# Cross-attention and mixture-of-experts block: softmax sums inverted in transposed form, LayerNorm rows moved to ScalarE, place one-hots rearranged

## The chip, the cores and the metric

The kernel runs on one core of a Trainium2 chip. The metric is the device time of one execution in microseconds (us). The engines are named as the profile names them: PE (TensorE matmuls) with PEld (its weight loads), DVE (VectorE), ACT (ScalarE), POOL (GpSimd) and SP (SyncE, which here only issues DMAs).

## The reference

The input x has 4 batches of 1024 tokens with 256 features; the context has 77 rows in each batch. The block is

```
x = x + attention(layernorm(x), ctx)        # 16 heads of 16, softmax over the 77 context rows
x = x + experts(layernorm(x))               # 8 experts, two per token, hidden size 1024
```

Attention is the usual one: q = LN(x) Wq + bq, k and v from the context, softmax(q k^T / 4) v, then Wo and bo. For the experts, `softmax(x Wg)` gives each token its two best experts and their gates; `dest = expert * cap + rank` with cap = 1076 gives each token its place in the expert's table (tokens past the capacity are dropped); the rows of each expert go through W1, gelu and W2 and are added back to their tokens, weighted by the gates.

## The kernel before

**Tiling.** The 4096 tokens are cut into 8 chunks of 512 (4 tiles of 128). Attention, routing and the place table are worked off in a software pipeline of steps k = -2 to 8 (`steps`). In step k, chunk k goes through scores, exp and values; chunk a = k+1 goes through its query projection, its score maxima and the stacking of its queries by DMA; chunk a+1 gets its LayerNorm (`xn`); and chunk j = k-1 is finished: division by the softmax sums, Wo, residual, second LayerNorm (`row`), gate logits, top two, places. The flags `ln_on`, `a_on`, `b_on`, `f_on` switch these four parts; steps 2 to 5 have all of them, step 6 has no LayerNorm, step 7 only scores and finishing, step 8 only finishing. After step 8 the experts run: 24 groups of 360 rows gathered by POOL with indirect DMAs, two matmul layers on PE, and an indirect DMA that adds the result to the output.

**Order.** Every engine has its own program, written out by hand, and the engines meet at semaphores that count up (`after(n)` is the count to wait for). Nothing is reordered: a wait holds all that stands behind it on its engine. Within a step PE, ACT and SP walk through 12 score tiles t = 0 to 11; constants such as `T_Q = 1`, `T_SPREAD = 2`, `T_WO = 3`, `T_X2T = 8`, `T_EX = 10`, `T_POS = 11` say at which t a piece of another chunk is put in.

**The division by the sums.** The values matmul (L529) has extra columns of ones, so its PSUM bank holds, under 64 rows of results, the softmax sums of 4 heads, each repeated on 8 partitions. ACT copies them to `dt` (L694) and the results to `ou` (L696). DVE inverts all of `dt`, 128 partitions by 512 tokens, at the start of the next step (L786, tile `rd`); PE spreads the inverses over the 16 rows of each head with a 0/1 matrix (L607, "the spread", two matmuls of four passes in all, into banks 0 and 1); DVE multiplies (`ot`, L800); PE applies Wo (L614). In step 1, DVE first waits for DMAs that store keys (`keys_kept`), because `rd` lies where the keys lay.

**The first LayerNorm.** DVE takes the statistics (L761, L768), POOL adds epsilon and raises to -1/2 (L1029, L1032), DVE writes the four normalised tiles `xn` (L853, subtract the mean, multiply by the root), PE transposes them (L670), ACT copies the transposed rows to `xT` (L741), and PE projects the queries (L595) at t = 1 of the next step; ACT then writes `qh` (L718) and DVE `ql` (L793).

**The place table.** DVE (`route`) splits each place into a tile number `hi` and an offset `lo`. DVE writes 8 one-hot tiles `hi_hot` (L953: equal to the tile number, times the token's number), POOL 8 one-hot tiles `lo_hot` (L1022), and PE multiplies the two (`pe_table`, L557, at t = 8 of the next step; for the last chunk after step 8). The experts' first gather waits for the finished table.

**The last step.** With no scores left, PE keeps itself busy with matmuls on constants (`pe_busy`, L565, each two passes): five before the spread, four before the transposes, one before the ranks, five before the last table, eight after it. DVE puts the low part of the first expert's weights (`low`, parts 1 and 3: `w1l` and `w2l`, L1203) into waits of this step, after ACT has written their high part at the end of step 7 (`high_first`, L1184 and L1185). POOL adds the bias to the residual (L999), clears `xin` (L1295) and takes the root for the second LayerNorm.

Of the kernel before, what the change touches and what calls it, by code (L numbers as in the profile page):

```python
# [61 lines left out]
T_TABLE = 8  # L62

# [15 lines left out]
C_SEL = C_TRI + P  # L79
C_BLK = C_SEL + 2 * P  # L80
# [11 lines left out]
def constants(np):  # L92
# [3 lines left out]
    for g in range(NG):  # L96
        for hl in range(GH):
            at = C_SEL + (g // 2) * P + 64 * (g % 2) + HD * hl
            c[32 * g + 8 * hl, at:at + HD] = 1
# [20 lines left out]
COUNTS = """xn_stats xn_mv xn_ve xn_rs xn_ready xt_psum xt_ready q_psum q_hi q_lo max_psum max_read negmax  # L120
# [35 lines left out]
def attention_and_experts(nc, ctx, whole, passed, banks, rows,  # L156
# [54 lines left out]
    with ExitStack() as attention:  # L211
# [10 lines left out]
        rs = brief("rs", [P, SUB], F32)  # L222
        xn = brief("xn", [P, SUB, D], F32)
# [19 lines left out]
    c_names = """tables ctx wk bias ident cst wq rest small k v kf kh kl vf fill kbh kbl hot ones_set  # L243
# [6 lines left out]
    rd = late("rd", [P, CH], F32)  # L250
# [21 lines left out]
    with ExitStack() as main:  # L272
# [294 lines left out]
        def pe_busy_first(pe):  # L567

            pe.wait_ge(cs["tables_clear"], 2)
            zeros = lo_hot[:].rearrange("p c t -> p (c t)")  # L570
            for _ in range(11):
                pe.matmul(banks[7][:], zeros[:, 0:P], zeros[:, 0:512], start=True, stop=True)

        def pe_step(pe, k, u, n, ln_on, a_on, b_on, f_on):
# [4 lines left out]
            for t in range(NT):  # L579
# [8 lines left out]
                if a_on and t == T_Q:  # L588
# [91 lines left out]
        def _(pe):  # L680
# [3 lines left out]
            pe_busy(pe, 5)  # L684
# [5 lines left out]
        def act_group(act, k, g):  # L690

            act.wait_ge(s["pv_tile"], after(NT * k + 3 * g + 3))
            act.wait_ge(s["rd_ready"], after(k))
# [3 lines left out]
               .then_inc(s["ou_ready"], 1)  # L697

        def act_step(act, k, u, n, ln_on, a_on, b_on, f_on):
            a, j, v = k + 1, k - 1, 1 - u  # L700
            for t in range(NT):
# [8 lines left out]
                if a_on and t == T_Q:  # L710
# [9 lines left out]
                    if not b_on:  # L720
# [57 lines left out]
        def dve_step(dve, k, u, n, ln_on, a_on, b_on, f_on):  # L778
            a, j, v = k + 1, k - 1, 1 - u
            if f_on:  # L780
                dve.wait_ge(s["dt_ready"], after(NG * (j + 1)))
# [3 lines left out]
                dve.wait_ge(s["rb_psum"], after(2 * j))  # L785
# [107 lines left out]
        def route(dve, j, v):  # L893
# [50 lines left out]
            dve.wait_ge(s["hi_hot"], after(TOPK * SUB * j))  # L944
# [6 lines left out]
            for r in range(TOPK):  # L951
                for i in range(SUB):
# [393 lines left out]
```

## Time and profile before

| what | value |
|---|---|
| median of 3 runs | 777.09 us (773.75 to 778.42) |
| profiled execution, whole time | 775.43 us |
| its span, first to last instruction | 773.6 us |
| mean granted TensorE clock | 0.968 of 2.4 GHz |
| PE busy | 717.9 us (93%) |
| PEld busy | 581.8 us (75%) |
| DVE busy | 452.2 us (58%) |
| ACT busy | 348.9 us (45%) |
| POOL busy | 375.2 us (48%) |

The whole time is 1.8 us above the span: that is what lies before the first and after the last instruction. A busy PE is not a PE at its peak, since the ends of matmuls are modelled; a wait is better read from when the next weight load starts. The attention steps end at 342.5 us; the rest of the span is the experts.

### The profile page before, as it was taken

The numbers are of one execution on the slowest core, as the hardware profiler recorded it, in microseconds if no ns is written. First come the engines' busy times: TensorE is split into PE (matmuls) and PEld (weight loads), VectorE is DVE, ScalarE is ACT, GpSimd is POOL, SyncE is SP. The second block draws the span as 40 slices with busy tenths as digits, with TensorE's granted clock in tenths as the row PEclk, the third lists the DMA queues.
The fourth block names the chain that finished last, engine by engine and source line by source line (L and its number), as shares of the span: only waits on it lengthen the run. The fifth ranks groups of instructions, "written<-read, shape, count | busy, mean of one in ns | idle before, by whom it ended". The sixth has DMA issues, their size and how long they took to land.

```text
span 773.6 us, 12224 instructions
## 1 busy us (share of the span) xinstructions
PE 717.9 (93%) x4223; PEld 581.8 (75%) x4223; DVE 452.2 (58%) x1157; ACT 348.9 (45%) x668; POOL 375.2 (48%) x365
## 2 busy tenths in 40 slices
PE   7786999999999988889999999999999999999993
PEld 3342555555565544549999999999999999999993
DVE  4783787888878757624735535447455365374431
ACT  2144344463544544115555455555455454555551
POOL 2430141323413054061766774757757668576643
PEclk9899999999999999789999999999999999999997
DMA  5676646737564553131342621512415325122222
GB/s 167 153 198 201 151 114 153 197 97 195 160 150 111 141 184 101 50 120 57 66 128 25 157 45 26 156 16 45 138 26 146 60 24 167 30 40 40 44 28 25
DMA packets 55910, 79.93 MB, mean 103 GB/s; under 512 B 20875, under 2 KB 45509, under 8 KB 53681
## 3 DMA queue, kind: packets, MB, share of 16 engines
q1 hardware_dynamic: 40057, 59.79, 26.8%
q0 software_dynamic: 14784, 17.47, 13.7%
q10 hardware_dynamic: 1008, 1.90, 1.0%
q8 instruction: 33, 0.54, 0.3%
q14 instruction: 28, 0.23, 0.1%
HBM read 40.56 MB, written 20.05 MB: 78 GB/s over the span
## 4 chain that ended last, share of the span: by engine, by line
PE 36%; POOL 12%; issue 8%; DVE 3%; ACT 1%; DMA 0%; POOLq 0%; DVEq 0%; ACTq 0%
PE bank L1136 18%; PE bank L1120 16%; POOL out L1286 5%; POOL xin L1261 4%; POOL b2g L1277 2%; DVE ys L1222 2%; PE bank L1104 1%; DVE hl L1232 0%; DMA xin<-rows,near 0%; PE bank L632 0%; POOL xr L999 0%; PE bank L565 0%; POOL xin L1295 0%; ACT hh L1177 0%; DVE hi_hot L953 0%
## 5 line engine op out<-in xcount | busy, mean ns | idle before, releaser
L1232 DVE TENSOR_TENSOR hl<-hf,hh 128x360 fp32r<-128x360 f32 x192 | 115.1, 605 | 193.1 <-ACT hf L1177 193.0
L1177 ACT ACTIVATE hh<-bank,b1s 128x360 fp32r<-128x360 f32 x192 | 107.8, 561 | 194.3 <-issue 102.1
L1286 POOL DMA_INDIRECT out<-ys,near x72 | 132.2, 1837 | 129.3 <-DVE ys L1222 114.6
L1136 PE MATMUL bank<-w2h,hh 128*120 128x256 f32 x576 | 162.5, 282 | 3.9 <-DVE ys L1222 3.5
L1136 PE MATMUL bank<-w2h,hl 128*120 128x256 f32 x576 | 161.9, 281 | 0.0
L1136 PE MATMUL bank<-w2l,hh 128*120 128x256 f32 x576 | 161.9, 281 | 0.0
L1136 PEld LDWEIGHTS bank<-w2h,hh 128*120 128x120 f32 x576 | 104.6, 182 | 6.5 <-issue 5.4
L1261 POOL DMA_INDIRECT xin<-rows,near x72 | 93.9, 1305 | 29.9 <-issue 22.9
L706 ACT ACTIVATE pr<-bank 102x512 f32<-102x512 f32 (+1 forms) x96 | 56.0, 593 | 113.7 <-PE bank L516 113.4
L1177 ACT ACTIVATE hf<-bank,b1s 128x360 f32<-128x360 f32 x192 | 106.3, 553 | 0.0
L1136 PEld LDWEIGHTS bank<-w2l,hh 128*120 128x120 f32 x576 | 104.7, 182 | 0.0
L1136 PEld LDWEIGHTS bank<-w2h,hl 128*120 128x120 f32 x576 | 104.7, 182 | 0.0
L529 PE MATMUL bank<-pr,vst 102*128 102x512 f32 (+1 forms) x192 | 100.9, 614 | 0.0
L1120 PE MATMUL bank<-xh,w1h 128*128 128x360 f32 x384 | 97.4, 335 | 1.3 <-DVE xl L1209 1.3
L1120 PE MATMUL bank<-xh,w1l 128*128 128x360 f32 x384 | 95.0, 329 | 0.0
L1120 PE MATMUL bank<-xl,w1h 128*128 128x360 f32 x384 | 94.7, 328 | 0.0
L1022 POOL TENSOR_SCALAR lo_hot<-cc,lo 128x120 bf16<-128x120 f32 x64 | 37.5, 602 | 66.3 <-DVE lo L948 66.3
L1120 PEld LDWEIGHTS bank<-xl,w1h 128*128 128x128 f32 x384 | 68.3, 189 | 0.0
L1120 PEld LDWEIGHTS bank<-xh,w1l 128*128 128x128 f32 x384 | 68.2, 190 | 0.0
L1029 POOL TENSOR_SCALAR ve<-mv 128x4 f32<-128x4 f32 x16 | 3.6, 226 | 128.3 <-issue 128.3
L516 PE MATMUL bank<-qs,kst 98*102 98x512 f32 (+1 forms) x96 | 60.4, 643 | 5.0 <-DMA qs<-nmt 3.5
L1120 PEld LDWEIGHTS bank<-xh,w1h 128*128 128x128 f32 x384 | 60.9, 190 | 1.5 <-DVE xl L1209 1.5
(132 smaller groups left out, 1011.2 us busy)
## 6 DMA issues: line engine op xcount, KB each, us to landing
qs<-qh SPq DMA_DIRECT2D x90, 128.0 KB
w1raw<-w SPq DMA_DIRECT2D x8, 1024.0 KB, 4.8
w2raw<-w SPq DMA_DIRECT2D x8, 1024.0 KB, 7.3
qs<-ql SPq DMA_DIRECT2D x45, 128.0 KB
rows<-row SPq DMA_DIRECT2D x8, 528.0 KB, 3.4
xt<-x SPq DMA_DIRECT2D x8, 512.0 KB, 6.3
xr<-x SPq DMA_DIRECT2D x8, 512.0 KB, 5.2
out<-x SPq DMA_DIRECT2D x8, 512.0 KB, 3.2
```

The source lines that it names most:

```text
L516: pe.matmul(SC[t % 2][0:TL[t % 3], :], kst[:, t, 0:TL[t % 3]], qs[:, u, 2 * (t % 6) + t // 6, :], start=True, stop=True).then_inc(s["sc_ps ...
L529: pe.matmul(PV[g % 2][:], vst[0:w, t, :], pr[0:w, t % NP, :], start=(t % 3 == 0), stop=(t % 3 == 2))\
L706: act.activation(pr[0:w, t % NP, :], SC[t % 2][0:w, :], ACT.Exp, scale=SCALE)\
L1022: pool.tensor_scalar(lo_hot[:, c, :], cc[:, C_LO:C_LO + TT], lo[:, c:c + 1], None, ALU.is_equal)\
L1120: mm = pe.matmul(o, w_[eo][:, kc, P * m:P * m + P], x_[:, x0, kc, 0:n], start=(k == 0), stop=(k == 5))
L1136: mm = pe.matmul(YB[t][0:TT, 0:D], h_[:, m % NH, TT * t:TT * t + TT], w_[eo][:, m, :], start=first, stop=final)
L1177: act.activation(h_[:, m % NH, 0:n], HB[at % 3][:, 0:n], ACT.Gelu_apprx_tanh, bias=b1s[:, e, m:m + 1]).then_inc(s[ready], 1)
L1222: dve.scalar_tensor_tensor(out=ys[0:TT, y0, t, :], in0=YB[t][0:TT, 0:D], scalar=gate_of(e, c, t), in1=b2g[0:TT, y0, t, :], op0=ALU.mult, o ...
L1232: dve.tensor_tensor(hl[:, m % NH, 0:n], hf[:, m % NH, 0:n], hh[:, m % NH, 0:n], ALU.subtract)\
L1261: pool.indirect_dma_start(xin[c][0:TT, t, :], None, rows[:, :], bass.IndirectOffsetOnAxis(ap=near[eo][:, 3 * c + t:3 * c + t + 1].bitcast( ...
L1277: pool.tensor_tensor(b2g[0:TT, y0, t, :], b2r[0:TT, e, :], gate_of(e, c, t).to_broadcast([TT, D]), ALU.mult).then_inc(s["b2g_ready"], 1)
L1286: pool.indirect_dma_start(out[:, :], bass.IndirectOffsetOnAxis(ap=near[eo][:, 3 * c + t:3 * c + t + 1].bitcast(U32), axis=0), ys[0:TT, y0, ...
```

## The change

It has four parts.

1. **Sums.** PE first transposes `dt` (`pe_sums`: four 128x128 transposes into bank 0, between the two halves of the query projection, or at t = 1 in steps without one). DVE inverts only one of each 8 equal columns, 64 elements per partition instead of 512. ACT widens the inverses by copying each 16 times (`rde`, two copies of 512 elements, at t = 1 behind the two `qh`). PE transposes `rde` back (eight transposes into banks 0 and 1) in place of the spread. The 0/1 matrix leaves the constants (256 columns of 128 rows).
2. **LayerNorm rows.** `xn` is written by ACT at t = 10, ahead of `ex` there, as scale times x plus bias. POOL makes the bias with two more operations (`ng`, `nb`).
3. **One-hots.** `hi_hot` becomes one operation of 576 elements, and the token's number goes into `lo_hot`. For the last chunk POOL makes three of the eight `lo_hot` tiles and DVE the other five.
4. **Last step.** DVE's `low` part 1 moves from before `ot` to behind it; `pe_busy` before the spread goes from 5 to 4 and before the last table from 5 to 3. One semaphore of the start (`kbl`) is split in two.

```
+        def pe_sums(pe, j):
+            pe.wait_ge(s["dt_ready"], after(NG * (j + 1)))
+            pe.wait_ge(s["over"], after(j))
+            for i in range(SUB):
+                mm = pe.transpose(banks[0][:, P * i:P * i + P], dt[:, P * i:P * i + P], ident)
+            mm.then_inc(s["dtt_psum"], 1)
...
                         mm.then_inc(s["q_psum"], 1)
+                        if f_on and m == 0:
+                            pe_sums(pe, j)
+                if f_on and not a_on and t == T_Q:
+                    pe_sums(pe, j)
                 if f_on and t == T_SPREAD:
                     if not b_on:
-                        pe_busy(pe, 5)
-                    pe.wait_ge(s["rd_ready"], after(j + 1))
-                    pe.wait_ge(s["over"], after(j))
+                        pe_busy(pe, 4)
...
                     for m in range(2):
-                        pe.matmul(banks[m][:], cc[:, C_SEL + P * m:C_SEL + P * m + P], rd[:], start=True, stop=True)\
-                          .then_inc(s["rb_psum"], 1)
+                        pe.wait_ge(s["rde_ready"], after(2 * j + m + 1))
+                        for i in range(SUB):
+                            mm = pe.transpose(banks[m][:, P * i:P * i + P], rde[:, i, P * m:P * m + P], ident)
+                        mm.then_inc(s["rb_psum"], 1)
...
             steps(pe, pe_step)
-            pe_busy(pe, 5)
+            pe_busy(pe, 3)
             pe_table(pe, NCH)
...
+        def act_normalize(act, c):
+            act.wait_ge(s["xn_nb"], after(c + 1))
+            act.wait_ge(s["xt_psum"], after(KC * c))
+            for i in range(SUB):
+                act.activation(xn[:, i, :], xt[:, i, :], ACT.Identity, bias=nb[:, i:i + 1],
+                               scale=rs[:, i:i + 1]).then_inc(s["xn_ready"], 1)
...
+                if f_on and t == T_Q:
+                    act.wait_ge(s["rd_ready"], after(j + 1))
+                    act.wait_ge(s["rb_psum"], after(2 * j))
+                    for m in range(2):
+                        act.activation(rde[:, :, P * m:P * m + P].rearrange("p i (h w) -> p i h w", w=HD),
+                                       rd[:, :, 8 * m:8 * m + 8].rearrange("p i (h w) -> p i h w", w=1)
+                                       .to_broadcast([P, SUB, 8, HD]), ACT.Copy).then_inc(s["rde_ready"], 1)
...
+                if ln_on and t == T_XN:
+                    act_normalize(act, a + 1)
...
             if f_on:
-                dve.wait_ge(s["dt_ready"], after(NG * (j + 1)))
+                dve.wait_ge(s["dtt_psum"], after(j + 1))
...
-                dve.reciprocal(rd[:], dt[:]).then_inc(s["rd_ready"], 1)
-            if k == NCH:
-                ffn["low"](dve, 1)
+                dve.reciprocal(rd[:], banks[0][:].rearrange("p (i h r) -> p i h r", i=SUB, r=8)[:, :, :, 0])\
+                   .then_inc(s["rd_ready"], 1)
...
                     dve.tensor_tensor(ot[:, m, :], banks[m][:], ou[:, m, :], ALU.mult).then_inc(s["ot_ready"], 1)
+            if k == NCH:
+                ffn["low"](dve, 1)
...
-            for r in range(TOPK):
-                for i in range(SUB):
-                    dve.tensor_scalar(hi_hot[:, SUB * r + i, :], cc[:, C_HI:C_HI + NTILES],
...
+            dve.tensor_tensor(hi_hot[:], bcast(cc[:, C_HI:C_HI + NTILES].rearrange("p (a n) -> p a n", a=1),
+                                               [P, TOPK * SUB, NTILES]),
+                              bcast(hi[:].rearrange("p (c a) -> p c a", a=1), [P, TOPK * SUB, NTILES]),
+                              ALU.is_equal).then_inc(s["hi_hot"], 1)
+            dve.wait_ge(s["lo_ready"], after(j + 1))
+            for c in range(LAST_LO if j == NCH - 1 else TOPK * SUB, TOPK * SUB):
+                dve.tensor_scalar(lo_hot[:, c, :], cc[:, C_LO:C_LO + TT], lo[:, c:c + 1],
+                                  cc[:, C_W + c % 2:C_W + c % 2 + 1], ALU.is_equal, ALU.mult).then_inc(s["lo_half"], 1)
...
-                for c in range(TOPK * SUB):
-                    pool.tensor_scalar(lo_hot[:, c, :], cc[:, C_LO:C_LO + TT], lo[:, c:c + 1], None, ALU.is_equal)\
+                for c in range(TOPK * SUB if k < NCH else LAST_LO):
+                    pool.tensor_scalar(lo_hot[:, c, :], cc[:, C_LO:C_LO + TT], lo[:, c:c + 1],
+                                       cc[:, C_W + c % 2:C_W + c % 2 + 1], ALU.is_equal, ALU.mult)\
...
+            if name == "xn":
+                pool.tensor_scalar(ng[:], moments[:, :, 0], -1.0, None, ALU.mult).then_inc(s["xn_ng"], 1)
+                pool.wait_ge(s["xn_rs"], after(c + 1))
+                pool.wait_ge(s["xn_ng"], after(c + 1))
+                pool.tensor_tensor(nb[:], ng[:], root[:], ALU.mult).then_inc(s["xn_nb"], 1)
```

The table's matmul waits for one `hi_hot` count per chunk, and for the last chunk for five `lo_half` and three `lo_hot`.

## Rows read from the trace of the kernel before

**Rows 1.** Stretches: steps 4, 5, experts: length, engines' busy time, clock, DMA
```profile
171.10:204.25 33.15, 31.61 (x139) 18.40 (x138) 27.02 (x97) 15.59 (x28) 9.72 (x13) 1.00 0.58 146
204.25:238.80 34.55, 33.16 (x139) 18.98 (x138) 28.03 (x103) 15.70 (x28) 9.68 (x14) 0.95 0.60 158
342.50:773.60 431.10, 413.37 (x3024) 410.41 (x3024) 211.44 (x340) 213.64 (x432) 270.72 (x219) 0.99 0.32 71
```

**Rows 2.** Waits, whole span: us in total, times, longest us
```profile
PEld bank L544 <- DVE mx L774: 31.9, 86, 0.9
PE bank L607 <- DVE rd L786: 10.1, 6, 5.6
```

**Rows 3.** Groups by line: shapes, count, busy us, mean ns of one, idle before
```profile
L786 DVE RECIPROCAL rd<-dt 128x512 f32<-128x512 f32 x8 | 26.7, 3342 | 11.1 <-issue 11.1
L906 DVE RECIPROCAL gate<-den 128x4 f32<-128x4 f32 x8 | 1.4, 175 | 0.0
L729 ACT ACTIVATE x2t<-bank 128x512 f32<-128x512 f32 x16 | 8.7, 594 | 21.2 <-PE bank L625 21.2
L1165 ACT ACTIVATE xh<-bank 128x360 fp32r<-128x360 f32 x48 | 20.0, 469 | 21.1 <-PE bank L1104 21.1
L853 DVE TENSOR_SCALAR xn<-xt,mv,rs 128x256 f32<-128x256 f32 x32 | 11.0, 407 | 4.8 <-POOL rs L1032 4.8
L971 DVE TENSOR_TENSOR table<-table,flagged 120x144 f32<-120x144 f32 x9 | 2.8, 308 | 0.0
```

**Rows 4.** Timeline, from step 2 to step 3: start, length, idle before
```profile
134.59 0.20 ACT L736 ACTIVATE ex<-dif 128x4 f32<-128x4 f32 x1 [0.46 <-DVE dif L876]
...
135.62 1.10 PEld L670 LDWEIGHTS bank<-cc,xn 128*128 128x128 f32 x8
...
136.96 1.09 ACT L741 ACTIVATE xT<-bank 128x512 f32<-128x512 f32 x2 [0.45 <-PE bank L670]
...
138.76 0.42 PEld L595 LDWEIGHTS bank<-xT,wq 128*128 128x128 f32 x2
...
142.62 0.69 ACT L718 ACTIVATE qh<-bank,bc 128x512 fp32r<-128x512 f32 x1 [0.94 <-PE bank L595]
...
144.18 1.98 PE L607 MATMUL bank<-rd,cc 128*128 128x512 f32 x4 [0.50 <-DVE rd L786]
...
145.44 1.45 DVE L800 TENSOR_TENSOR ot<-bank,ou 128x512 f32<-128x512 f32 x2
```

**Rows 5.** Timeline of step 1: inverse and spread
```profile
72.77 3.35 DVE L786 RECIPROCAL rd<-dt 128x512 f32<-128x512 f32 x1 [11.08 <-issue]
...
76.18 3.42 PE L607 MATMUL bank<-rd,cc 128*128 128x512 f32 x4 [5.64 <-DVE rd L786]
```

**Rows 6.** Timeline of step 7: inverse and spread
```profile
272.40 3.34 DVE L786 RECIPROCAL rd<-dt 128x512 f32<-128x512 f32 x1
...
275.79 2.56 PE L607 MATMUL bank<-rd,cc 128*128 128x512 f32 x4 [2.03 <-DVE rd L786]
```

**Rows 7.** Timeline of step 8: inverse to output projection
```profile
301.10 1.89 ACT L1185 ACTIVATE w2h<-w2raw 128x2048 fp32r<-128x2048 f32 x1
...
302.92 2.34 POOL L999 TENSOR_TENSOR xr<-xr,bo_row 128x1024 f32<-128x1024 f32 x1
...
303.17 4.23 DVE L1203 TENSOR_TENSOR w1l<-w1raw,w1h 128x2048 fp32r<-128x2048 f32 x1
...
307.33 1.27 DVE L800 TENSOR_TENSOR ot<-bank,ou 128x512 f32<-128x512 f32 x2
...
308.06 5.26 PE L614 MATMUL bank<-wo,ot 128*128 128x256 f32 x16 [2.77 <-DVE ot L800]
```

**Rows 8.** Timeline of step 8: the last one-hots and the filler before the table
```profile
326.07 7.32 PE L565 MATMUL bank<-cc 128*128 128x512 f32 x10
...
327.97 2.07 DVE L953 TENSOR_SCALAR hi_hot<-cc,hi 128x72 bf16<-128x72 f32 x8
...
328.29 4.70 POOL L1022 TENSOR_SCALAR lo_hot<-cc,lo 128x120 bf16<-128x120 f32 x8 [10.82 <-DVE lo L948]
```

More of the change, by code:

```diff
@@ L62 @@
 T_TABLE = 8
+T_XN = 10
+LAST_LO = 3
 def segments():
@@ L78 @@
 C_TRI = C_ID + P
-C_SEL = C_TRI + P
-C_BLK = C_SEL + 2 * P
+C_BLK = C_TRI + P
 C_ON = C_BLK + 8 * S
@@ L95, in constants @@
     c[:, C_TRI:C_TRI + P] = np.triu(np.ones((P, P)), 1)
[L96 to L99, printed above, removed]
     for h in range(8):
@@ L222, in attention_and_experts @@
         rs = brief("rs", [P, SUB], F32)
+        nb = brief("nb", [P, SUB], F32)
+        ng = brief("ng", [P, SUB], F32)
         xn = brief("xn", [P, SUB, D], F32)
@@ L242, in attention_and_experts @@
             kbl = psb("kbl", [P, B, 2, 8 * S], F32R)
-    c_names = """tables ctx wk bias ident cst wq rest small k v kf kh kl vf fill kbh kbl hot ones_set
+    c_names = """tables ctx wk bias ident cst wq rest small k v kf kh kl vf fill kbh kbl kbl_rest hot ones_set
         k_first k_first_low v_first diag kept kept_low tables_clear base_set""".split()
@@ L249, in attention_and_experts @@
     xr = late("xr", [P, SUB, D], F32)
-    rd = late("rd", [P, CH], F32)
+    rd = late("rd", [P, SUB, H], F32)
+    rde = late("rde", [P, SUB, D], F32)
     ot = late("ot", [P, 2, CH], F32)
@@ L396, in dve_context_rest @@
                 for m in range(2):
-                    diagonal(dve, kbl, kl, b, m, cs["kbl"])
+                    diagonal(dve, kbl, kl, b, m, cs["kbl_rest"])
             dve.memset(ones[:], 1.0).then_inc(cs["small"], 1)
@@ L550, in pe_table @@
             pe.wait_ge(cs["tables_clear"], 2)
-            pe.wait_ge(s["hi_hot"], after(TOPK * SUB * j))
-            pe.wait_ge(s["lo_hot"], after(TOPK * SUB * j))
+            pe.wait_ge(s["hi_hot"], after(j))
+            if j == NCH:
+                pe.wait_ge(s["lo_half"], TOPK * SUB - LAST_LO)
+                pe.wait_ge(s["lo_hot"], TOPK * SUB * (j - 1) + LAST_LO)
+            else:
+                pe.wait_ge(s["lo_hot"], after(TOPK * SUB * j))
             pe.wait_ge(s["tab_sum"], after(j))
@@ L692, in act_group @@
             act.wait_ge(s["pv_tile"], after(NT * k + 3 * g + 3))
-            act.wait_ge(s["rd_ready"], after(k))
+            act.wait_ge(s["dtt_psum"], after(k))
             act.activation(dt[32 * g:32 * g + 32, :], PV[g % 2][64:96, :], ACT.Copy).then_inc(s["dt_ready"], 1)
@@ L784, in dve_step @@
                     dve.wait_ge(s["kbm_loaded"], 16)
-                dve.wait_ge(s["rb_psum"], after(2 * j))
-                dve.reciprocal(rd[:], dt[:]).then_inc(s["rd_ready"], 1)
-            if k == NCH:
-                ffn["low"](dve, 1)
+                dve.wait_ge(s["rde_ready"], after(2 * j))
+                dve.reciprocal(rd[:], banks[0][:].rearrange("p (i h r) -> p i h r", i=SUB, r=8)[:, :, :, 0])\
+                   .then_inc(s["rd_ready"], 1)
             if a_on:
@@ L943, in route @@
             dve.wait_ge(s["shifted_ready"], after(j + 1))
-            dve.wait_ge(s["hi_hot"], after(TOPK * SUB * j))
+            dve.wait_ge(s["hi_hot"], after(j))
             dve.tensor_scalar(hi[:], shifted[:], -ROUND, None, ALU.add).then_inc(s["hi_ready"], 1)
@@ L950, in route @@
             dve.wait_ge(s["tab_psum"], after(j + 1))
-            for r in range(TOPK):
-                for i in range(SUB):
-                    dve.tensor_scalar(hi_hot[:, SUB * r + i, :], cc[:, C_HI:C_HI + NTILES],
-                                      hi[:, SUB * r + i:SUB * r + i + 1], cc[:, C_W + i % 2:C_W + i % 2 + 1],
-                                      ALU.is_equal, ALU.mult).then_inc(s["hi_hot"], 1)
+            dve.tensor_tensor(hi_hot[:], bcast(cc[:, C_HI:C_HI + NTILES].rearrange("p (a n) -> p a n", a=1),
[6 more added lines that the diff above has]
+                                  cc[:, C_W + c % 2:C_W + c % 2 + 1], ALU.is_equal, ALU.mult).then_inc(s["lo_half"], 1)
         def add_table(dve, j):
@@ L1014, in pool_step @@
                 elif not b_on:
-                    pool.wait_ge(cs["kbl"], 2 * B)
+                    pool.wait_ge(cs["kbl_rest"], 2 * (B - 1))
                     keep_keys(pool, 32, kbl, cs["kept_low"])
```

6 lines of the change are left out of this document (1 added, 5 removed).

## The prediction

> **What bounds the kernel now.** I read the view of the stretches first, one step at a time: its columns are the length, the busy time of PE, PEld, DVE, ACT and POOL (each with its count), the granted clock, and the DMA share and rate. A full step takes 33 us with PE busy for 31.6, and the experts take 431.1 us with PE busy for 413.4 [rows 1]. The change touches no instruction of the experts, so I cost that stage at nothing; what is at stake lies ahead of it. DVE is busy for 27 us of a step, so it is not full: work taken from it is worth only what PE waits for. That is the second view, the waits: PE waited for the inverse in six of eight steps, 10.1 us in all and 5.6 at most [rows 2]. The timelines of single steps then show how unlike these waits are: half a microsecond in step 3 [rows 4], 5.64 in step 1 [rows 5], 2.03 in step 7 [rows 6]. In step 8 the wait behind it is longer: PE stands 2.77 us before the output projection, because DVE works on expert weights ahead of `ot` [rows 7]. I therefore cost the change by steps, not by DVE's saved time.
>
> **Prices.** Inverse: 512 elements take 3.34 us and 4 take 0.175 [rows 3], so 64 take about 0.55 on the straight line between; the bounds are 0.18 and 3.34. A transpose issues every 0.14 us (eight in 1.10 [rows 4]). ACT's copy of 512 columns takes 0.59 [rows 3], two in a row 1.09 [rows 4]; the two widening copies read each element 16 times, which no row shows, so 1.1 is my value, between 1.0 and twice that. ACT's `xn` row: 360 columns take 0.47 and 512 take 0.59 [rows 3], hence 0.38 for 256; a bias read per partition adds 0.1 (`qh`, 0.69 against 0.59 [rows 3, 4]), and I take the same for the scale: 0.58 each, 2.0 us for four that overlap by 0.1, as the pair of copies does, bounds 1.2 and 2.8. The Trainium skill's "ScalarE: Activation LUTs", section "What ACT_TABLE_LOAD costs", puts about 0.093 us on each per-partition operand; no row here has two, and by it the four would also take 2.0. `hi_hot` in one operation: 144 elements take 0.31 [rows 3], and at 1 ns for each further one 576 take 0.76, bounds 0.3 and the 2.07 of the eight it replaces [rows 8].
>
> **Full steps (2 to 6).** In step 3 the last weight load of the query projection starts at 141.56, the seventh 0.4 us apart after the pair at 138.76 [rows 4]. Four transposes ahead of it push it, and with it the second `qh`, back by 0.56: `qh` runs from 143.18 to 143.87. The inverse lies beside that (PE's transposes end near 141.3, DVE needs 0.55) and is ready long before. ACT then widens until 144.9; PE's last four transposes follow, and their result can be read 0.25 after the last load, as `xT` follows the transposes of `xn` [rows 4]: 145.8. The old spread ended at 146.16 [rows 4]. So the new path, which hangs on PE and ACT instead of DVE, is 0.3 us shorter where PE waited for the inverse, in steps 3 to 5, and about 0.5 longer in steps 2 and 6, where it did not. PE's own work stays: twelve transposes are 1.7 us, the spread's issue was four passes of 0.42 [rows 4]. The 2.8 us off the inverse, the 1.3 off `hi_hot` and the four `xn` of 0.34 to 0.41 thus become idle time of DVE.
>
> At t = 10 ACT gets 2.0 us of `xn` ahead of `ex`, the last exp and two copies; behind these waits `xT`. It ended at 138.05, and the projection began at 138.76 [rows 4], so 0.7 of slack. ACT also stood idle there for 0.46 before `ex` and 0.45 before `xT` [rows 4]. 2.0 less 0.1 of overlap, 0.9 of idle time and 0.7 of slack leaves 0.3: the projection starts that much later, in four steps. Sum for steps 2 to 6: 3 x 0.3 gained, 2 x 0.5 and 4 x 0.3 lost, about 1.3 us lost; bounds 3.5 lost (0.7 from each of five steps) and 0.5 gained (no delay of the projection). POOL's two new operations on 4 elements lie beside ACT's exps; `lo_hot` with one more factor hides there too, as POOL is busy for under 10 us of a step [rows 1]; without that cover each tile would hold up the next residual.
>
> **Step 1.** DVE starts at 72.77 in either kernel, as the wait for the stored keys does not move [rows 5]. The inverse ends at 73.3 instead of 76.1, ACT widens until 74.5 and PE's transposes are through by 75.4. The old spread, on the slow clock (3.42 us against 1.98 in step 3 [rows 4, 5]), ended at 79.60. Of the 4.2 I take 4.0, since the residual, which SP loads behind the same keys, is then only just in time; 2.6 if the slow clock falls on the transposes and the projection behind them as well (1.4 for a slow stretch, below).
>
> **Step 7.** No projection lies here. The inverse starts about when it did, 272.4, but ends at 272.7; the two first exps of the step are over by then, ACT widens until 273.9, and PE is through by 274.7. The old spread ended at 278.35 and was slowed in part, 2.56 us against 1.98 [rows 4, 6]. Gain 3.6, and 0.4 for the slow clock that reached the projection behind it: 4.0, bounds 2.6 (a slow stretch stays) and 4.4. From there PE runs without waits to the end of the step, so the gain stays.
>
> **Step 8, spread.** Here ACT has the two large weight copies ahead of the widening: the second ends at 302.99 [rows 7]. Widening runs to 304.1, transposes to about 304.8, and `ot` (1.27 to 1.45 [rows 4, 7]) to 305.8. The old `ot` ended at 308.60 [rows 7], since `w1l` stood ahead of it: 2.8 gained. `w1l` now follows, and must be over before the residual add, which needs half the projection: 305.8 + 1.7 + 0.4 = 307.9. In the trace `w1l` took 4.23 us, from 303.17, with POOL's residual add running from 302.92 to 305.26 [rows 7]. If that add held it, 2.1 us went to waiting and it now takes 2.1 to 2.3 and ends at 308.1; if anything on POOL would, 4.2 and 310.0. By the Trainium skill's "SBUF — State Buffer", section "Who interferes with whom", a DVE operation with two SBUF inputs is held by POOL operations that read SBUF and not by ones that only write it, and what POOL then runs is a fill; by that rule it is 308.1, and the lengths in the trace agree. The projection took 5.26 us with the wait and a slow clock ahead of it [rows 7], where 16 passes at step 3's pace take 3.4; the new one follows a busy PE. I take 0.6 for that: 3.4 gained, bounds 2.8 and 3.9.
>
> **Step 8, table.** The last table waited for POOL: eight tiles from 328.29 to 332.99, and for PE's filler, ten passes of 0.73 until 333.39 [rows 8]. New: three tiles on POOL, 1.8 us; on DVE one `hi_hot`, 0.76, and five tiles of about 0.27 (eight smaller ones took 2.07 [rows 8]), 2.1 together; six passes of filler, 4.4. All end near 330.5: 2.3 gained, bounds 1.5 and 2.9. Everything from table to first gather follows.
>
> **Start.** The first `xn` lies bare: ACT's rows are 0.17 longer each than DVE's, and POOL's two operations come ahead of them. 0.3 lost, bounds 0 and 0.7. The shorter constants and the split semaphore I cost at nothing, as DMAs on the same queue (bound: 0.5 either way) cover them.
>
> **Sum.** 4.0 + 4.0 + 3.4 + 2.3 - 1.3 - 0.3 = 12.1 us off the profiled execution's 775.43 (span 773.6 and 1.8 around it) gives 763.3. That execution lies 1.7 below the median of the runs, 777.09 (773.75 to 778.42), so for the median I say 765.0.
>
> **Rivals.** (a) The bare stretches pay only their lower bounds, and ACT's queue costs its upper one: 2.6 + 2.6 + 2.8 + 1.5 - 3.5 - 0.7 = 5.3, which gives 771.8, within 1%. For it: the slow clock comes after waits of PE that don't vanish wholly. Against: the waits shrink to under 3 us. Chance 0.19. (b) DVE sets the pace of full steps after all: PE waits 31.9 us for its score maxima in small pieces [rows 2], and if 2.8 us of DVE time came back in each of five steps, 14 more would go: 751. Against it: the maxima stand behind `ot`, and `ot` waits for PE in either kernel. Chance 0.07. (c) Slower: PE's clock. Twelve transposes per chunk replace four long passes; if they don't hold the full clock, each chunk gets up to two more stretches at 1.2 GHz, one at the spread and one at the next chunk's projection. One costs 1.4 us (step 5 at 0.95 against step 4 at 1.00 [rows 1]), so 16 cost 22.4 and give 787; it decides from nine on, and from 15 the kernel is over 1% slower. Against it: step 4 has sixteen transposes already and a mean clock of 1.00 [rows 1]. The Trainium skill's "TensorE: Matmul & The Clock Gate", Part 4, says that the full clock does not engage for transposes; the 0.14 us pitch [rows 4] speaks against it inside busy steps. Chance 0.06.
>
> **Numbers.** The forecast has the other 0.68; its own range is 760 to 769. The range 757 to 773 takes in (a), the bounds of the forecast and one stretch of slow clock more or less; it leaves out (b), (c) and the tails, under 2 in 10. A change of 1%, 7.8 us, is about what a measurement tells from none. Faster: most of the forecast (0.64), (b) and a little of (a), 0.73. Same: the rest of both, 0.22. Slower 0.05.
>
> **What would show it.** In the trace after: the inverse at 0.4 to 0.7 us; in step 1 the transposes of `rde` within 2 us of the inverse's start; no wait of PE for `rd` above 2 us; full steps of 32 to 34 us as before, with DVE busy 5 us less (27 to 22); `xT` later after the last exp; the first gather about 12 us earlier. If full steps shorten by 2 us or more, (b) holds; if the clock of full steps falls below 0.95, (c). I am wrong most easily in ACT: widening copies of 1 us each, or an `xn` that waits for POOL, would take 1 us from every full step.

## The result and the profile after

The changed kernel takes 765.99 us (765.01 to 769.24 in four runs), against 776.53 us (773.75 to 778.42) for the kernel before: a ratio of 0.9872, with a 95% interval of 0.9836 to 0.9908. The forecast was 765.0. A total that near says little by itself, so I go through the parts.

The page of the changed kernel, busy time of the engines and TensorE's granted clock in 40 slices:

```profile
span 764.6 us, 12340 instructions
PE 713.3 (93%) x4281; PEld 582.5 (76%) x4281; DVE 411.3 (54%) x1074; ACT 371.5 (49%) x716; POOL 390.9 (51%) x376
PEclk9799999999999999799999999999999999999997
```

DVE has lost 41 us of work (452.2 before), ACT has gained 23, PE has lost 5. The span is 9.0 us shorter (773.6 before). So 32 of DVE's 41 us became idle time.

The stretches of the changed kernel, with the columns of [rows 1]. Each begins at the weight load of a step's first scores; the lines are steps 1, 3, 4, steps 7 and 8 together, and the experts:

```profile
68.05:103.11 35.06, 32.64 (x145) 19.47 (x146) 20.62 (x82) 16.60 (x31) 5.33 (x7) 0.95 0.60 160
...
135.73:171.86 36.13, 32.88 (x148) 20.00 (x147) 22.02 (x87) 18.30 (x35) 11.77 (x15) 0.95 0.57 150
171.86:204.43 32.57, 31.30 (x148) 18.83 (x147) 21.76 (x87) 18.28 (x35) 11.82 (x15) 1.00 0.58 149
...
271.51:334.81 63.30, 55.55 (x234) 31.98 (x233) 33.19 (x131) 22.25 (x36) 31.11 (x36) 0.92 0.37 115
334.81:764.00 429.19, 411.85 (x3024) 408.89 (x3024) 211.16 (x340) 213.69 (x432) 271.78 (x219) 0.99 0.32 71
```

Set beside the same stretches of the kernel before, cut in the same way, the two profiled executions differ by:

| stretch | before, us | after, us | gained | forecast |
|---|---|---|---|---|
| up to step 1's first scores | 65.31 | 68.05 | -2.7 | -0.3 |
| step 1 | 40.58 | 35.06 | +5.5 | +4.0 |
| steps 2 to 6 | 164.03 | 168.40 | -4.4 | -1.3 |
| steps 7 and 8 | 72.59 | 63.30 | +9.3 | +9.7 |
| experts | 431.09 | 429.79 | +1.3 | 0 |
| span | 773.6 | 764.6 | +9.0 | +12.1 |

The gain lies in the three bare places that were named for it. What is short of the forecast was lost mainly in two places that were not: the start, and step 3 of the five full ones (36.13 us, 32.98 before). Step 6 is 2.0 us longer in this trace too, at a mean clock of 0.95; in the other traces it is 31.46 to 31.53, so most of that belongs to this execution. DVE falls from 27 to 22 us of a full step, and step 4 is only 0.6 us shorter for the whole change (32.57, with 33.15 before [rows 1]).

Step 1 after the change, from the timeline (start, length, idle time ahead of it), which answers [rows 5]:

```profile
75.47 0.56 DVE L819 RECIPROCAL rd<-bank 128x64 f32<-128x64 f32 x1 [16.22 <-issue]
76.07 1.15 ACT L753 ACTIVATE rde<-rd 128x512 f32<-128x512 f32 x2 [1.04 <-DVE rd L819]
76.84 1.08 PE L623 MATMUL bank<-cc,rde 128*128 128x128 f32 x8 [1.44 <-ACT rde L753]
77.60 1.29 DVE L832 TENSOR_TENSOR ot<-bank,ou 128x512 f32<-128x512 f32 x2 [0.34 <-PE bank L623]
```

From the start of the inverse to the end of PE's last transpose it is 2.45 us (77.92 - 75.47); before, from the inverse to the end of the spread, 6.83 (79.60 - 72.77). PE's wait of 5.64 us is one of 1.44.

The last step after the change, from the timeline, which answers [rows 7, 8]:

```profile
296.82 0.56 DVE L819 RECIPROCAL rd<-bank 128x64 f32<-128x64 f32 x1 [0.74 <-issue]
300.25 1.13 ACT L753 ACTIVATE rde<-rd 128x512 f32<-128x512 f32 x2
301.77 1.29 DVE L832 TENSOR_TENSOR ot<-bank,ou 128x512 f32<-128x512 f32 x2 [4.40 <-PE bank L623]
301.95 2.36 POOL L1031 TENSOR_TENSOR xr<-xr,bo_row 128x1024 f32<-128x1024 f32 x1
302.98 3.48 DVE L1241 TENSOR_TENSOR w1l<-w1raw,w1h 128x2048 fp32r<-128x2048 f32 x1
304.25 2.15 POOL L1333 MEMSET xin<- 120x792 f32 x3
306.38 1.41 DVE L847 TENSOR_TENSOR x<-bank,xr 128x256 f32<-128x256 f32 x4
322.15 0.75 DVE L980 TENSOR_TENSOR hi_hot<-cc,hi 128x576 bf16<-128x576 f32 x1
322.47 2.75 POOL L1054 TENSOR_SCALAR lo_hot<-cc,lo 128x120 bf16<-128x120 f32 x3 [11.32 <-DVE lo L977]
322.82 1.39 DVE L986 TENSOR_SCALAR lo_hot<-cc,lo 128x120 bf16<-128x120 f32 x5
325.48 0.60 PE L561 MATMUL bank<-hi_hot,lo_hot 128*120 128x72 bf16 x8 [0.43 <-POOL lo_hot L1054]
```

`ot` now waits 4.40 us for PE, whose transposes wait for ACT (`rde` at 300.25, behind the two weight copies): PE's two waits for DVE, 0.99 us before the spread and 2.77 before the output projection [rows 7], have become one of 0.85 us for ACT before the transposes. Counted from step 7's first scores, `ot` ends 31.55 us in (303.06 - 271.51), where it ended 38.68 in (308.60 - 269.92).

### The profile page after: what moved, and what is told of

It reads as the page before. It is cut to its first block, busy times and chain, and to the rows that moved or that the text cites. A ratio compares the mean times of both kernels' runs of the same rounds, so it can differ in the third digit from the quotient of the medians.

```text
span 764.6 us, 12340 instructions
## 1 busy us (share of the span) xinstructions
PE 713.3 (93%) x4281; PEld 582.5 (76%) x4281; DVE 411.3 (54%) x1074; ACT 371.5 (49%) x716; POOL 390.9 (51%) x376
## 4 chain that ended last, share of the span: by engine, by line
PE 36%; POOL 12%; issue 7%; DVE 3%; ACT 1%; DMA 0%; POOLq 0%; DVEq 0%; ACTq 0%
PE bank L1174 18%; PE bank L1158 16%; POOL out L1324 5%; POOL xin L1299 4%; POOL b2g L1315 2%; DVE ys L1260 2%; PE bank L1142 1%; DVE hl L1270 0%; PE bank L648 0%; DMA xin<-rows,near 0%; POOL xr L1031 0%; POOL xin L1333 0%; ACT hh L1215 0%; POOL lo_hot L1054 0%; POOL near L1291 0%
## 5 line engine op out<-in xcount | busy, mean ns | idle before, releaser
L1299 POOL DMA_INDIRECT xin<-rows,near x72 | 94.4, 1311 | 29.9 <-issue 22.9
L1054 POOL TENSOR_SCALAR lo_hot<-cc,lo 128x120 bf16<-128x120 f32 x59 | 47.1, 813 | 64.1 <-DVE lo L977 64.1
L807 DVE TENSOR_REDUCE mx<-bank 128x4 f32<-128x308 f32 x128 | 54.3, 470 | 13.4 <-PE bank L544 11.9
```

Source lines behind the costliest of these rows:

```text
L807: dve.tensor_reduce(mx[:, i, GH * g:GH * g + GH], MAXB[a == 0][c % len(MAXB[a == 0])][:, 0:GROWS].rearrange("p (h s) -> p h s", h=GH), AX_ ...
L1054: pool.tensor_scalar(lo_hot[:, c, :], cc[:, C_LO:C_LO + TT], lo[:, c:c + 1], cc[:, C_W + c % 2:C_W + c % 2 + 1], ALU.is_equal, ALU.mult)\
L1299: pool.indirect_dma_start(xin[c][0:TT, t, :], None, rows[:, :], bass.IndirectOffsetOnAxis(ap=near[eo][:, 3 * c + t:3 * c + t + 1].bitcast( ...
```

## The experiments

The lengths of the stretches in all kernels, each from its own trace (the first column up to step 1's first scores; steps 7 and 8 together):

| kernel | start | 1 | 2 | 3 | 4 | 5 | 6 | 7+8 |
|---|---|---|---|---|---|---|---|---|
| before | 65.31 | 40.58 | 32.20 | 32.98 | 33.18 | 34.56 | 31.11 | 72.59 |
| after | 68.05 | 35.06 | 32.62 | 36.13 | 32.57 | 33.95 | 33.13 | 63.30 |
| after_again | 69.00 | 37.25 | 32.63 | 35.85 | 32.58 | 32.54 | 31.53 | 62.22 |
| start | 67.31 | 34.13 | 32.63 | 35.93 | 32.59 | 34.03 | 31.47 | 62.17 |
| xn_dve | 65.10 | 35.98 | 32.55 | 36.66 | 32.54 | 33.98 | 31.46 | 63.78 |
| tail_old | 69.04 | 35.99 | 32.62 | 36.48 | 32.58 | 33.99 | 31.46 | 65.38 |
| sums_only | 65.94 | 35.92 | 32.53 | 36.79 | 32.74 | 32.78 | 31.46 | 66.98 |
| kbm_early | 68.63 | 34.75 | 32.61 | 32.61 | 32.58 | 32.51 | 31.51 | 63.52 |
| hold | 67.92 | 34.43 | 32.61 | 34.82 | 33.95 | 32.50 | 31.51 | 63.54 |
| best | 65.93 | 35.98 | 32.53 | 32.54 | 32.55 | 32.55 | 31.46 | 63.03 |

Where a full step differs by about 1.4 us between kernels (step 5: 32.5 or 34.0), the mean granted clock is 0.95 in the longer one and 1.00 in the other. The first four experiments below were timed together, beside a kernel before of 774.94 us (771.99 to 778.16), the last four beside one of 776.21 (771.65 to 779.87).

**The changed kernel again (after_again).** No edit.

> The changed kernel once more, as the measure for the others of this call. Both theories: 764 to 768 us, first gather about 8 us earlier than in the kernel before, steps 1, 7 and 8 together some 13 us shorter, and the start (up to the first scores of step 1) about 2.7 us longer. If the start's loss and the wait of PE for the keys' DMA in step 3 (2 us) were chance, they are gone here.

Measured 766.7 us (764.04 to 768.34), ratio 0.9885 (0.9857 to 0.9914). Step 3 is long in it too (35.85) and the start is late (69.00): the two losses belong to the kernel, not to one execution. Step 6 is 31.53 here and step 1 37.25, at a mean clock of 0.91: those two differ between executions of one kernel. The first gather starts 9.0 us earlier than before, and 7.8 in the first trace, where about 12 were forecast.

**The start (start).** DVE holds the key products until POOL has the bias of `xn`:

```
 def dve_context_rest(dve):
+    dve.wait_ge(s["xn_nb"], after(2))
     for b in range(1, B):
```

> The changed kernel, with one more wait: in step -1 DVE begins its key products only after POOL has written the LayerNorm bias of chunk 1. Theory A (with xn gone from DVE, DVE runs its key products, two SBUF inputs each, beside POOL's root, and holds POOL up): POOL's four operations take about 2 us there instead of 3.4, the xn rows of chunk 1 start 1.5 to 2.5 us earlier, the first scores of step 1 come 1.5 to 2.5 us earlier, and the whole is 1.5 to 2.5 us below the changed kernel. Rival B (the start is late because ACT's rows are longer and stand behind others on ACT): POOL's operations keep their lengths, and the whole is equal within 0.5 us or later.

Measured 764.15 us (762.58 to 765.46), ratio 0.9861 (0.9834 to 0.9887): 2.5 us below the changed kernel timed beside it, with intervals that overlap. Step 1 begins at 67.31, 0.7 and 1.7 us sooner than in the two traces of the changed kernel, where Theory A said 1.5 to 2.5. The timeline of the changed kernel at this place:

```profile
34.04 0.18 DVE L801 BATCH_NORM_AGGREGATE mv<-st 128x2 f32<-128x6 f32 x1 [0.18 <-issue]
34.14 4.32 DVE L278 TENSOR_TENSOR kbh<-kh,cc 128x616 fp32r<-128x616 f32 x6
34.43 0.57 POOL L1062 TENSOR_SCALAR ve<-mv 128x4 f32<-128x4 f32 x1 [9.13 <-issue]
35.09 1.44 POOL L1065 TENSOR_TENSOR rs<-ve,half 128x4 f32<-128x4 f32 x1
36.62 0.52 POOL L1067 TENSOR_SCALAR ng<-mv 128x4 f32<-128x4 f32 x1
37.28 0.53 POOL L1070 TENSOR_TENSOR nb<-ng,rs 128x4 f32<-128x4 f32 x1
37.85 2.07 ACT L720 ACTIVATE xn<-xt,nb,rs 128x256 f32<-128x256 f32 x4 [4.03 <-POOL nb L1070]
```

and of the experiment:

```profile
35.46 0.22 POOL L1063 TENSOR_SCALAR ve<-mv 128x4 f32<-128x4 f32 x1 [9.50 <-issue]
35.77 1.05 POOL L1066 TENSOR_TENSOR rs<-ve,half 128x4 f32<-128x4 f32 x1
36.90 0.25 POOL L1068 TENSOR_SCALAR ng<-mv 128x4 f32<-128x4 f32 x1
37.30 0.20 POOL L1071 TENSOR_TENSOR nb<-ng,rs 128x4 f32<-128x4 f32 x1
37.53 4.35 DVE L278 TENSOR_TENSOR kbh<-kh,cc 128x616 fp32r<-128x616 f32 x6 [2.28 <-POOL nb L1071]
```

Four operations on four elements each take 3.4 us (34.43 to 37.81) beside DVE's products of two SBUF inputs, and 2.0 (35.46 to 37.50) without them; each one has the length that the same kind has elsewhere (`ve` 0.23 and `rs` 1.04 in step 8). Before, DVE wrote `xn` itself, stood waiting for the root, and so kept away from POOL while POOL worked; freed from `xn`, it began the products just then. From the end of the statistics (`mv`) to the end of the four rows it is 5.7 us in the five kernels with `xn` on ACT and no wait added, 4.36 here, and 2.98 in the four with `xn` on DVE. So the share of this collision is 1.3 to 1.4 us. That POOL has four operations in a row instead of two (0.7 us more), and ACT's rows take 2.07 us where DVE's four took 1.38, is the rest. The rows of chunk 0, earlier in the start, end 1.3 to 2.0 us later too, and 1 to 2 us are caught up again before step 1: the three shares are those of one chunk, not a sum that gives the start. The Trainium skill's "SBUF — State Buffer", section "Who interferes with whom", says that a DVE instruction with two SBUF inputs contends with GpSimd instructions that read SBUF; the trace agrees, with 0.57 against 0.22 us for the first of the four.

**LayerNorm rows back on DVE (xn_dve).** Part 2 alone is undone:

```
 # ACT, t = T_XN
-    act_normalize(act, a + 1)
 # DVE, end of the step
+    for i in range(SUB):
+        dve.tensor_scalar(xn[:, i, :], xt[:, i, :], mv[:, i, 0:1], rs[:, i:i + 1],
+                          ALU.subtract, ALU.mult).then_inc(s["xn_ready"], 1)
 # POOL: ng and nb are left out
```

> The changed kernel with the first LayerNorm's rows back on DVE at their old place (and POOL's two operations for the bias left out). Theory A (DVE's relief pays nothing, ACT's rows cost at the start and 0.3 us in each of four full steps): 2.5 to 4 us below the changed kernel, 762 to 764 us; the query projection of full steps starts about 0.3 us sooner after the step's first scores. Rival B (work taken off DVE shortens the full steps, 1.4 us in each of steps 1 to 5): 5 to 7 us above the changed kernel, about 772.

Measured 765.36 us (761.05 to 769.64), ratio 0.9868 (0.983 to 0.9905): not to be told from the changed kernel; neither theory's time came out (762 to 764, about 772). The start is the old one again (65.10), and full steps with DVE's `xn` (32.54 and 32.55) are 0.1 us shorter than with ACT's (32.57 to 32.63). Over the traces, the kernels with `xn` on ACT and no wait added reach step 1 at 67.92 to 69.04, those with `xn` on DVE at 65.10 to 65.94: by the traces part 2 costs about 3 us at the start and pays for them in no stretch; the whole times are too close to show it.

**The tail of the kernel before (tail_old).** `w1l` ahead of `ot`, all eight last `lo_hot` on POOL, PE's filler 5 and 5 again:

```
-LAST_LO = 3
+LAST_LO = 8
...
     dve.reciprocal(rd[:], ...)
+if k == NCH:
+    ffn["low"](dve, 1)
```

> The changed kernel with the last step as before: DVE's w1l ahead of ot, all eight last lo_hot tiles on POOL, five fillers before the spread and five before the last table. Theory A as predicted (the spread's part of step 8 is worth 3.4 us, the table's 2.3): 5 to 6 us above the changed kernel. Rival B (with a short inverse w1l falls into DVE's wait for ACT's copies and costs nothing ahead of ot, so that only the table's part is lost): 2 to 3 us above it.

Measured 770.72 us (764.82 to 773.01), ratio 0.9925 (0.9886 to 0.9964), 4.0 us above the changed kernel timed beside it, between the two theories. The timeline of step 8 in this kernel:

```profile
297.68 0.56 DVE L818 RECIPROCAL rd<-bank 128x64 f32<-128x64 f32 x1 [0.76 <-issue]
299.44 2.29 DVE L1240 TENSOR_TENSOR w1l<-w1raw,w1h 128x2048 fp32r<-128x2048 f32 x1 [1.20 <-ACT w1h L1221]
302.63 1.29 DVE L833 TENSOR_TENSOR ot<-bank,ou 128x512 f32<-128x512 f32 x2 [0.90 <-PE bank L622]
306.95 1.42 DVE L846 TENSOR_TENSOR x<-bank,xr 128x256 f32<-128x256 f32 x4 [3.03 <-POOL xr L1030]
321.26 0.75 DVE L979 TENSOR_TENSOR hi_hot<-cc,hi 128x576 bf16<-128x576 f32 x1
321.58 6.32 POOL L1053 TENSOR_SCALAR lo_hot<-cc,lo 128x120 bf16<-128x120 f32 x8 [9.85 <-DVE lo L976]
328.95 0.31 DVE L995 SCALAR_TENSOR_TENSOR flagged<-bank,base 120x144 f32<-120x144 f32 x1 [6.94 <-issue]
```

`w1l` starts at 299.44, is over at 301.73, and `ot` still waits 0.90 us for PE: once the inverse is short, `w1l` ahead of `ot` costs nothing. The residual `x` starts 34.79 us after step 7's first scores here (306.95 - 272.16) and 34.87 in the changed kernel (306.38 - 271.51); there it waited for `w1l`, here it waits for POOL's `xr`. What this kernel loses in the last steps is the table: from the start of `lo` to the first weight load of the table's matmul 6.95 us, against 3.39 in the changed kernel and 5.33 before. It is worse than before because `lo_hot` now has a second factor: 6.32 us for eight, 4.70 before [rows 8].

**Part 1 alone (sums_only).** The kernel before with the division in the new form. Two small pieces of the other parts stay in: the split semaphore of the start, and the token's number in `lo_hot`; `hi_hot` has eight operations again:

```
-LAST_LO = 3
+LAST_LO = 8
...
-dve.tensor_tensor(hi_hot[:], bcast(...), bcast(...), ALU.is_equal)
+for c in range(TOPK * SUB):
+    dve.tensor_scalar(hi_hot[:, c, :], cc[:, C_HI:C_HI + NTILES], hi[:, c:c + 1], 1.0, ALU.is_equal, ALU.mult)
... # xn on DVE as in xn_dve, the tail as in tail_old
```

> The kernel before with the first part of the change alone (sums inverted in transposed form, widened by ACT); LayerNorm rows, one-hots, w1l and fillers as before. Theory A (all of the gain of steps 1, 7 and of the spread in step 8 is the short inverse): steps 7 and 8 together some 7 us shorter than before, step 1 3 to 6 us shorter, step 3 3 us longer for the keys' DMA; 766 to 770 us. Rival B (the parts need one another: without the relief of DVE the chain over ACT gives back in each full step what the inverse saves): 772 us or more.

Measured 766.55 us (763.85 to 769.4), ratio 0.9881 (0.9831 to 0.993): the whole gain of the change, within what can be told. Parts 2 to 4 come to about nothing: against this kernel the shared table gives 3.5 us at the end (3.39 us from `lo` to its matmul, 6.89 in this kernel) and the start takes 2 to 3 back. Of the 3.5 us, 1.6 only make good the second factor that `lo_hot` keeps here (5.33 before); this is also why steps 7 and 8 are 5.6 us shorter than before and not the 7 expected.

**The keys' load earlier (kbm_early).** In every kernel with the new division step 3 was 2.9 to 3.8 us longer than before. PE's timeline in step 3 of the changed kernel:

```profile
142.05 1.09 PE L623 MATMUL bank<-cc,rde 128*128 128x128 f32 x8 [0.29 <-ACT rde L753]
142.89 0.48 PE L516 MATMUL bank<-qs,kst 98*104 98x512 f32 x1
145.34 0.55 PE L544 MATMUL bank<-kbm,qh 128*128 128x308 f32 x2 [1.97 <-DMA kbm<-k_diag]
147.19 5.09 PE L630 MATMUL bank<-wo,ot 128*128 128x256 f32 x16
```

and what follows it, by stretches:

```profile
146.80:150.20 3.40, 3.40 (x10) 2.74 (x10) 0.96 (x2) 0.00 (x0) 0.00 (x0) 0.50 0.92 212
```

The division is through and PE stands 1.97 us for a DMA, the next batch's keys for the score maxima (`kbm`, read by L544); 1.5 us after the wait the granted clock is at its lower level, 1.2 GHz (0.50), for 3.4 us, and the output projection takes 5.09 us instead of 3.6 (3.62 in step 7). The same is seen in all six kernels in which PE waits 1.74 to 2.69 us at this place: a stretch of 3.4 us at 1.2 GHz begins 0.0 to 1.7 us after the wait. The experiment issues this load a step earlier, behind the maxima that free the tile:

```
-if a_on and b_on and u == 1 and n > 0:
-    sp.wait_ge(s["max_psum"], after(SUB * NG * a))
-    sp.dma_start(kbm[:]..., k_diag[n + 1])
...
+if k in (2, 4):
+    sp.wait_ge(s["max_psum"], after(SUB * NG * (a + 1)))
+    sp.dma_start(kbm[:]..., k_diag[n + 1])
```

> The changed kernel with one DMA moved: the keys for the score maxima of the next batch (kbm) are loaded in steps 2 and 4, behind the negated maxima, instead of at the head of steps 3 and 5. Theory A (the changed kernel's step 3 is 3.3 us longer than before because PE waits 2 us for this DMA and then runs a stretch at half the clock): step 3 takes 32 to 33 us instead of 36, and the whole is 2.5 to 4 us below the changed kernel, 762 to 764 us. Rival B (step 3 is long for another reason, and the wait would be followed by DVE's anyway): within 1 us of the changed kernel.

Measured 762.32 us (760.28 to 763.41), ratio 0.9824 (0.9788 to 0.9859). The stretch of its step 3:

```profile
135.99:168.60 32.61, 31.30 (x148) 18.83 (x147) 21.82 (x87) 18.31 (x35) 11.78 (x15) 1.00 0.57 147
```

Step 3 is 32.61 us, as steps 2 and 4, the wait is gone, and the granted clock is 1.00 in all five full steps. So the wait for the load was the cause of step 3's loss, and the slow stretch followed from the wait. PE does the same twelve transposes per division here.

**Queries held until the keys have landed (hold).** Why is the load late? Before, it took 6.5 us from its issue in step 3; in the changed kernel 8.3, in after_again 8.2, in sums_only 8.8. SP begins to stack the new queries 6.47 us after step 3's first scores, where it was 7.28 before, so these transfers now lie on the load's last part. The experiment lets SP wait for the load before it stacks:

```
     sp.wait_ge(s["sc_psum"], after(NT * k))
+    if b_on and u == 1 and n > 0:
+        sp.wait_ge(s["kbm_loaded"], 16 * (n + 1))
```

> The changed kernel, in which SP starts to stack the queries of steps 3 and 5 only after kbm has landed. Theory A (kbm is late in step 3 because the queries, ready sooner with the short inverse, are sent while it is on its way): it lands about 6.5 us after its issue, as in the kernel before, not 8.3, and PE's wait for it falls from 2.0 to below 0.5 us. Rival B (the queries do not slow it): it lands after 8.1 to 8.7 us again, and PE waits as long.

Measured 764.73 us (764.42 and 765.05 in two runs), ratio 0.9857 (0.9801 to 0.9912). From PE's timeline in its step 3:

```profile
143.61 0.55 PE L546 MATMUL bank<-kbm,qh 128*128 128x308 f32 x2 [1.00 <-DMA kbm<-k_diag]
```

The load takes 7.4 us, PE waits 1.00 us instead of 1.97, and step 3 is 34.82. Neither theory's figures came out; by this trace the queries' transfers are about half of the delay. The other half is there before any query is sent: `xt`, the load issued just ahead of this one, lands 7.0 us after its issue here and 6.9 to 7.2 in step 3 of all kernels with the new division, where it took 6.1 before. Why, and why step 5's load takes 6.3 to 6.5 us in the same kernels, stays open. Step 3 is 2.2 us longer than in kbm_early, and 1.0 of it is the wait; no slow stretch follows this wait, and the one that goes with the rest begins 28.5 us into the step.

**Put together (best).** xn_dve, kbm_early and `w1l` ahead of `ot`; the shared last table and its shorter filler stay.

> The changed kernel with kbm loaded early, the first LayerNorm's rows back on DVE, and w1l ahead of ot again. Theory A (rows on ACT cost some 2 to 3 us at the start and 0.1 in each full step, w1l ahead of ot is free, step 3 loses its wait): 759 to 762 us. Rival B (these losses overlap, or the clock takes them back): 763 to 766.

Measured 759.83 us (758.0 to 764.2), ratio 0.9804 (0.9765 to 0.9843), faster than the kernel before. The changed kernel was not timed beside it; its ratios were 0.9872 and 0.9885, and the interval of the second (0.9857 to 0.9914) lies above this one. Its stretches up to step 1 and of steps 3, 7 and 8:

```profile
38.72:65.93 27.21, 23.73 (x72) 11.83 (x73) 17.91 (x46) 14.87 (x26) 7.85 (x14) 0.94 0.77 197
134.44:166.98 32.54, 31.38 (x147) 18.86 (x146) 22.91 (x90) 16.63 (x30) 11.32 (x13) 1.00 0.58 148
263.54:326.57 63.03, 53.98 (x234) 31.21 (x232) 32.40 (x132) 22.25 (x36) 32.91 (x36) 0.95 0.37 115
```

The old start, no long step and the short end are in one kernel. Against kbm_early, timed beside it, the intervals overlap.

## Why the prediction was right, and where it was wrong

**Prices.** From nearest rows they came out well, with two exceptions:

| operation | forecast, us | measured, us |
|---|---|---|
| inverse of 64 elements | 0.55 | 0.56 |
| two widening copies | 1.1 | 1.13 to 1.15 |
| four `xn` rows on ACT | 2.0 | 2.07 |
| `hi_hot` in one operation | 0.76 | 0.75 |
| five `lo_hot` on DVE | 1.35 | 1.39 |
| three `lo_hot` on POOL | 1.8 | 2.75 |
| `w1l` behind `ot` | 2.1 to 2.3 | 3.48 |

The added factor on POOL's `lo_hot` was costed at nothing and took 0.2 us each (median 0.77 us, 0.58 before); the first of the last three took 1.17, and ran beside DVE's `hi_hot`, which now has two SBUF inputs. For `w1l` I had POOL's add over before it starts; since step 7 was shorter as well, DVE came to `w1l` at 302.98, while the add ran until 304.31. Alone `w1l` takes 2.29 us (tail_old), so it lost 1.2 to 1.33 us of overlap, and none to the fill that ran behind the add until 306.40. This agrees with the rule of the Trainium skill that the prediction names ("SBUF — State Buffer", section "Who interferes with whom"); what failed was the time at which the two meet.

**Step 1: mechanism right, size left to the clock.** The path from inverse to transposes shrank by 4.4 us, where I had 4.0 to 4.2. The stretch gained 5.5 in this trace, beyond the bound of 4.2, and 3.3 in after_again, inside it. What differs is the clock: the mean of this step was 0.92 before, and is 0.95 and 0.91 in the two traces. The bound left out that a stretch at the lower clock could go. The statement that DVE starts at 72.77 in either kernel was wrong: the inverse starts at 75.47, since the whole start is 2.7 later. Counted from the step's first scores it hardly moved (7.4 us in, 7.5 before).

**Steps 7 and 8: right in sum, with one wrong reason.** 9.3 us against 9.7. `ot` ended 7.1 us earlier, counted from step 7's first scores, where the two steps' terms give 6.8 (4.0 and 2.8). But I gave `w1l`'s move as the reason for step 8's share, and tail_old has the same `x` with `w1l` back in front. The inverse, 3.34 us long, had kept `w1l` out of the wait in which it now fits. The table gave 1.9 us against before (5.33 to 3.39), where the term was 2.3 with bounds of 1.5 and 2.9.

**Full steps: step 3 was the miss.** Without step 3 the five steps come out a little better than forecast: 32.5 to 32.6 us in steps 2, 4 and 5 and 31.5 in step 6 at full clock, that is 0.4 lost in steps 2 and 6 each (forecast 0.5 to 0.8), 0.6 gained in step 4 (forecast 0). Steps 5 and 6 have a slow stretch in this trace, and none in after_again. `xn` on ACT costs 0.1 us of a step, not 0.3. The step of my working that failed is that I let the spread end earlier and asked of ACT and PE alone what is late next, with every transfer left as it was. The answer was a DMA, and the trace of before had it, from the timeline of step 3 and from the view of waits:

```profile
139.56 0.65 SPq L435 DMA_DIRECT2D kbm<-k_diag  x1
...
146.06 0.37 PEld L544 LDWEIGHTS bank<-kbm,qh 128*128 128x128 f32 x2 [0.32 <-DMA kbm<-k_diag]
146.24 0.45 PE L544 MATMUL bank<-kbm,qh 128*128 128x308 f32 x2
...
PEld bank L544 <- DMA kbm<-k_diag: 1.1, 2, 0.7
```

This load landed 6.5 us after its issue, at 146.02, and the weight load that needs it had already stood 0.32 us for it: the load had no slack, and the view of waits had it, with 1.1 us in steps 3 and 5. In the changed kernel the same weight load stands 2.30 us. Counted from the step's first scores, it is ready for the keys only 0.3 us sooner than before (7.3 us in, 7.6 before), as forecast; the load lands 1.6 us later (9.6 us in, 7.9 before). So the term failed less by what PE gained than by the load, which I had left at its old time and which takes 8.3 us instead of 6.5. The loss of 2.9 to 3.8 us (35.85 to 36.79, against 32.98) is larger than the wait, because the lower clock follows it.

**The start: wrong term.** 0.3 us with a bound of 0.7, and the runs show 2.6 to 3.7. Two of its pieces were on my list (POOL's two operations, ACT's slower rows) and were costed too low; the third, that DVE's next work would run into POOL's small operations, I had not looked for, though the same contention stood in the sum for step 8.

**The rivals.** (a), the lower bounds everywhere, 771.8: its two losses came (4.4 and 2.7 us, above even its own), but the bare stretches paid nearly in full or more, so its sum is not what happened. (b), DVE as the pace: refuted by sums_only and xn_dve, in which DVE is busy for 22.9 to 23.8 us of a full step, and by the changed kernel with 21.8 to 22.0; steps of all three are 32.5 to 32.8, outside step 3 and where the clock is 1.00. The waits for the score maxima are what they were (31.9 us):

```profile
PEld bank L544 <- DVE mx L807: 31.9, 83, 0.9
PE bank L623 <- ACT rde L753: 3.7, 7, 1.4
```

PE's waits for the inverse, 10.1 us [rows 2], are 3.7 us for `rde`. (c), the clock by transposes: refuted by kbm_early and best, which have the same twelve transposes in place of four long passes and a granted clock of 1.00 in steps 2 to 6. The slow stretches that full steps have at times (step 5 before, steps 5 and 6 after) begin 27.7 to 28.5 us into the step, in the kernel before as in the changed one, and not at the division.

The forecast of the median and its result are 1 us apart, while the profiled executions differ by 9.0 us, not 12.1. The losses missed (2.4 at the start, 3.1 in the full steps) were partly covered by step 1 (1.5 more) and the experts (1.3), and the profiled execution of before had been 1.7 below its median, where the changed kernel's is 0.4 above its own. So the closeness of the total is in part luck: the experts' 1.3 us (0 in after_again) and part of step 1's are differences between executions, not gains of the change.

## What to carry to other kernels

Where an engine is taken off a wait, look in the trace of before for every transfer that the operation behind it needs, however small its row in the view of waits: a DMA with a wait of 0.32 us in step 3 took 1.9 us longer in the changed kernel, and cost more than any edit of this change did in a full step. What goes earlier can also slow a transfer that is on its way (hold). An engine that is freed starts its next work earlier, and that work meets other neighbours; and an operation moved off an engine that is not full is paid where it lands (part 2: 3 us at the start, nothing gained). When a change has several parts, run its largest one alone: here it carried the whole gain.

## What the runs showed that was not expected

Three of POOL's operations on four elements per partition took 0.52 to 0.57 us each beside DVE products with two SBUF inputs, and 0.20 to 0.25 without; the root took 1.44, and 1.05 without. PE's wait of 1.97 us in a full step was followed, 1.5 us later, by a stretch at 1.2 GHz, and the two together cost step 3 3.1 us. A copy on ACT that reads each element 16 times goes at nearly the pace of a plain one (1.13 to 1.15 us for two of 512, 1.09 for two plain ones [rows 4]). The keys' load takes 4.0 to 4.1 us from issue to landing where no other load of SP is under way (kbm_early and best), and 6.2 to 8.8 at its old place, behind three other transfers.
